# A DiT block on one core: the setup rebuilt, with one transfer per packed weight on two queues and the low halves of w1 and w2 on GpSimd

### What is the reference?

```python
mod = swish(c) @ w_mod + b_mod
sh_msa, sc_msa, g_msa, sh_mlp, sc_mlp, g_mlp = split(mod, 6)
xn = ln(x) * (1 + sc_msa) + sh_msa
q, k, v = heads(xn @ w_qkv + b_qkv)
q, k = ln(q) * g_q, ln(k) * g_k
o = softmax(q @ k.T * HD ** -0.5) @ v
x = x + g_msa * (o @ w_proj + b_proj)
xn2 = ln(x) * (1 + sc_mlp) + sh_mlp
x = x + g_mlp * (gelu(xn2 @ w1 + b1) @ w2 + b2)
```

### What does the change do?

The host packs each weight with its repeated tail rows and its bias, so that one transfer brings it. The transfers are issued by two engines, SyncE and ScalarE. VectorE normalises sequence 0 before it waits for weights; w_qkv is centred, rounded and split tile by tile, and its v columns get their low half on GpSimd. ScalarE takes over the first modulation. The gate products move ahead of the projections and the second set of modulation columns behind them. ScalarE rounds w2 in three pieces between the reads of sequence 0, and GpSimd does the low halves of w1 (in two parts) and of w2, then the reciprocal root for sequence 1 (`ln_power(0, 1)`). Memsets move from VectorE to GpSimd.

```diff
-        mod_bank = (5, 3)
+        mod_bank = (5, 6)
+        gate_bank = (3, 5)
...
             sp.dma_start(cond[:, :, :], condT.rearrange("(k p) b -> p k b", p=KM)).then_inc(s_cond, 16)
+            sp.dma_start(x_ln[:, :, :], x_seqs[0]).then_inc(s_x, 16)
+            sp.dma_start(raw_w[:, :, W_QKV:W_QKV + 3 * H], qkv_rows).then_inc(s_qkvraw, 16)
             for i, g in enumerate((g_q, g_k)):
                 sp.dma_start(g_both[:, i, :], row(g).broadcast_to((P, HD))).then_inc(s_g, 16)
-            sp.dma_start(x_ln[:, :, :], x_seqs[0]).then_inc(s_x, 16)
...
+            sp.dma_start(raw_mod[0:KMP, :, 2 * H:NMOD], mod_rest).then_inc(s_modrest, 16)
+            sp.dma_start(raw_w[:, :, W_1:W_1 + MLP], w1_rows).then_inc(s_w1raw, 16)
...
+            nc.gpsimd.memset(mod_all[:, :, :, :], 0.0).then_inc(s_fixed, 1)
+            nc.gpsimd.memset(b2_rows[:, :].bitcast(F32), 0.0).then_inc(s_fixed, 1)
+            nc.gpsimd.memset(ones_r[:, :].bitcast(F32), 1.0).then_inc(s_fixed, 1)
             pool.wait_ge(s_const, 2)
             ln_power(0, 0)
-            proj, mlp, low = slice(W_PROJ, W_PROJ + H), slice(W_1, W_1 + MLP), slice(2 * TAIL, STACK)
+            nc.gpsimd.memset(v_ext[:, :, :, HD + 1:VW], 0.0).then_inc(s_fixed, 1)
+            nc.gpsimd.memset(v_ext[:, :, :, HD:HD + 1], 1.0).then_inc(s_fixed, 1)
...
+            v_cols, proj, mlp, low = slice(QK, 3 * H), slice(W_PROJ, W_PROJ + H), slice(W_1, W_1 + MLP), slice(2 * TAIL, STACK)
+            pool.wait_ge(s_vhi, 1)
+            nc.gpsimd.tensor_tensor(w_lo[:, :, v_cols], raw_w[:, 0:2, v_cols], w_hi[:, :, v_cols], ALU.subtract).then_inc(s_wv, 1)
             pool.wait_ge(s_projhi, 1)
-            nc.gpsimd.tensor_tensor(w_lo[:, :, proj], raw_w[:, 0:2, proj], w_hi[:, :, proj], ALU.subtract).then_inc(s_low, 1)
-            pool.wait_ge(s_low, 1)
+            nc.gpsimd.tensor_tensor(w_lo[:, :, proj], raw_w[:, 0:2, proj], w_hi[:, :, proj], ALU.subtract).then_inc(s_wproj, 1)
+            pool.wait_ge(s_wv, 1)
+            pool.wait_ge(s_wproj, 1)
             nc.gpsimd.tensor_tensor(w_tail[low, proj], raw_w[low, 2, proj], w_tail[low, proj], ALU.subtract).then_inc(s_wproj, 1)
-            pool.wait_ge(s_wproj, 1)
-            pool.wait_ge(s_w1hi, 1)
-            nc.gpsimd.tensor_tensor(w_lo[:, :, mlp], raw_w[:, 0:2, mlp], w_hi[:, :, mlp], ALU.subtract).then_inc(s_w1, 1)
+            pool.wait_ge(s_wproj, 2)
             pool.wait_ge(s_gain, 1)
             for t in range(TILES):
                 qk_gain(0, t)
+                pool.wait_ge(s_w1hi, 1)
+                nc.gpsimd.tensor_tensor(w_lo[:, t, mlp], raw_w[:, t, mlp], w_hi[:, t, mlp], ALU.subtract).then_inc(s_w1, 1)
+            pool.wait_ge(s_w2hi, 4)
+            nc.gpsimd.tensor_tensor(w2_lo[:, :, :], raw_w2, w2_hi[:, :, :], ALU.subtract).then_inc(s_w2, 1)
+            pool.wait_ge(s_w1, 2)
+            pool.wait_ge(s_w2, 1)
+            nc.gpsimd.tensor_tensor(b2_rows[0:2, :], gate2[0:2, :], b2_rows[0:2, :], ALU.subtract).then_inc(s_w2, 1)
+            pool.wait_ge(s_w2, 2)
             ln_power(0, 1)
...
+            pe.wait_ge(s_fixed, 1)
             mod_columns(mod_bank[0], 0)
             pe.wait_ge(s_ident, 1)
             for j in range(3):
                 ln_transpose(0, 0, j)
             pe.wait_ge(s_modrest, 16)
-            mod_columns(mod_bank[1], 1)
-            pe.wait_ge(s_wqkv, 1)
-            qkv(0, 0)
-            pe.wait_ge(s_mod, 2)
-            qkv(0, 1)
+            pe.wait_ge(s_mod, 1)
             for i, kind in enumerate((2, 5)):
-                last = mod_product(psum[0:SEQS, 6 + i, 0:H], lambda k, rows: silu[0:rows, k, :],
+                last = mod_product(psum[0:SEQS, gate_bank[i], 0:H], lambda k, rows: silu[0:rows, k, :],
                                    lambda k, rows: raw_mod[0:rows, k, kind * H:(kind + 1) * H])
             last.then_inc(s_gatemm, 1)
-            pe.wait_ge(s_gate, 1)
+            pe.wait_ge(s_wv, 1)
+            pe.wait_ge(s_wqkv, 3)
+            qkv(0, 0)
+            pe.wait_ge(s_gate, 2)
+            qkv(0, 1)
             pe.wait_ge(s_xv[0], 3)
+            mod_columns(mod_bank[1], 1)
+            pe.wait_ge(s_mod, 2)
             pe.wait_ge(s_const, 2)
             for n in range(4):
...
+            act.dma_start(raw_mod[0:KMP, :, 0:2 * H], mod_msa).then_inc(s_modraw, 16)
...
-                act.wait_ge(s_raw, 96)
+                act.wait_ge(s_raw, 16)
                 nc.scalar.activation(w_hi[:, :, cols], raw_w[:, 0:2, cols], ACT.Copy)
                 nc.scalar.activation(w_tail[0:TAIL3 + 1, cols], raw_w[0:TAIL3 + 1, 2, cols], ACT.Copy).then_inc(s_hi, 1)
+            def round_w2(part):
+                f = slice(part * FT // 3, (part + 1) * FT // 3)
+                act.wait_ge(s_w2raw, 32)
+                nc.scalar.activation(w2_hi[:, f, :], raw_w2[:, f, :], ACT.Copy).then_inc(s_w2hi, 1)
+            act.dma_start(raw_w[:, :, W_PROJ:W_PROJ + H], proj_rows).then_inc(s_projraw, 16)
+            act.dma_start(raw_w2, w2_rows).then_inc(s_w2raw, 16)
+            act.dma_start(gate2[0:2, :], b2).then_inc(s_w2raw, 16)
             act.wait_ge(s_bias0, 1)
+            round_weights(QK, H, s_qkvraw, s_vhi)
+            qk = slice(0, QK)
+            for k in range(2):
+                act.wait_ge(s_centred, k + 1)
+                nc.scalar.activation(w_hi[:, k, qk], raw_w[:, k, qk], ACT.Copy).then_inc(s_qkhi, 1)
+            act.wait_ge(s_centred, 3)
+            nc.scalar.activation(w_tail[0:TAIL3 + 1, qk], raw_w[0:TAIL3 + 1, 2, qk], ACT.Copy).then_inc(s_qkhi, 1)
+            for j in range(3):
+                modulate(0, 0, j)
             round_weights(W_PROJ, H, s_projraw, s_projhi)
-            act.wait_ge(s_centred, 1)
-            round_weights(W_QKV, 3 * H, s_qkvraw, s_qkvhi)
+            act.wait_ge(s_gatemm, 1)
+            for i in range(2):
+                nc.scalar.activation(gate_rows[:, i, :], psum[0:SEQS, gate_bank[i], 0:H], ACT.Copy).then_inc(s_gate, 1)
+            qkv_read(0, 0)
             round_weights(W_1, MLP, s_w1raw, s_w1hi)
-            act.wait_ge(s_w2raw, 48)
-            act.wait_ge(s_const, 2)
-            nc.scalar.activation(w2_hi[:, :, :], raw_w2, ACT.Copy)
-            nc.scalar.activation(b2_rows[0:1, :], gate2[0:1, :], ACT.Copy).then_inc(s_w2hi, 1)
-            qkv_read(0, 0)
             qkv_read(0, 1)
             qk_high(0, 0)
-            act.wait_ge(s_gatemm, 1)
-            nc.scalar.activation(gate_rows[:, :, :], psum[0:SEQS, 6:8, 0:H], ACT.Copy).then_inc(s_gate, 1)
+            round_w2(0)
             q_read(0, 0)
             qk_high(0, 1)
+            round_w2(1)
             q_read(0, 1)
             q_read(0, 2)
-            for s in (s_wproj, s_w1, s_w1tail, s_w2):
-                act.wait_ge(s, 1)
+            round_w2(2)
+            act.wait_ge(s_fixed, 2)
+            nc.scalar.activation(b2_rows[0:1, :], gate2[0:1, :], ACT.Copy).then_inc(s_w2hi, 1)
+            for s, n in ((s_wproj, 2), (s_w1, 2), (s_w1tail, 1)):
+                act.wait_ge(s, n)
...
+            nc.vector.memset(table_in[:, :], 0.0)
             nc.vector.memset(w_tail[TAIL3:STACK, :].bitcast(F32), 0.0).then_inc(s_bias0, 1)
...
             dve.wait_ge(s_setup, done)
             nc.vector.tensor_tensor(silu[0:KM, :, :], cond_tanh[:, :, :], cond[:, :, :], ALU.mult).then_inc(s_silu, 1)
+            dve.wait_ge(s_x, 16)
+            ln_statistics(0, 0, x_ln)
+            ln_variance((0, 0))
+            normalise(0, 0, x_ln)
+            dve.wait_ge(s_qkvraw, 16)
+            rows_of = (P, P, STACK)
+            for k, rows in enumerate(rows_of):
+                step(nc.vector.tensor_reduce(col_mean[0:rows, k, :], heads(raw_w[0:rows, k, 0:QK]), AX.X, ALU.add))
+            summed = done - 3
+            for k, rows in enumerate(rows_of):
+                dve.wait_ge(s_setup, summed + k + 1)
+                nc.vector.scalar_tensor_tensor(
+                    heads(raw_w[0:rows, k, 0:QK]),
+                    col_mean[0:rows, k, :].rearrange("p (h o) -> p h o", o=1).broadcast_to((rows, 2 * NH, HD)), -1.0 / HD,
+                    heads(raw_w[0:rows, k, 0:QK]), ALU.mult, ALU.add).then_inc(s_centred, 1)
+            for k in range(2):
+                dve.wait_ge(s_qkhi, k + 1)
+                nc.vector.tensor_tensor(w_lo[:, k, 0:QK], raw_w[:, k, 0:QK], w_hi[:, k, 0:QK], ALU.subtract).then_inc(s_wqkv, 1)
+            low = slice(2 * TAIL, STACK)
+            dve.wait_ge(s_vhi, 1)
+            dve.wait_ge(s_qkhi, 3)
+            nc.vector.tensor_tensor(w_tail[low, 0:3 * H], raw_w[low, 2, 0:3 * H], w_tail[low, 0:3 * H], ALU.subtract).then_inc(s_wqkv, 1)
...
+            dve.wait_ge(s_fixed, 1)
+            mod_read(0)
+            dve.wait_ge(s_mod, 1)
+            nc.vector.tensor_copy(mod_cur[0][:, :, :], mod_all[:, 0:2, :, 0]).then_inc(s_modc[0], 1)
...
-            dve.wait_ge(s_qkvraw, 96)
...
-            nc.vector.tensor_copy(mod_cur[0][:, :, :], mod_all[:, 0:2, :, 0]).then_inc(s_modc[0], 1)
```

(135 more changed lines are left out.)

### What does the profiler show before the change?

How to read it: one execution, slowest core, us unless ns; L and a number is a source line. 1 busy time by engine, 2 the same in 40 slices (tenths; PEclk the granted TensorE clock), 3 DMA queues, 4 the chain that set the end, 5 groups by cost and what they waited for, 6 DMA issues and landing times.

```text
span 362.6 us, 8201 instructions
## 1 busy us (share of the span) xinstructions
PE 319.7 (88%) x2796; PEld 281.6 (78%) x2796; DVE 275.5 (76%) x776; ACT 201.0 (55%) x326; POOL 71.3 (20%) x156
## 2 busy tenths in 40 slices
PE   0879169937999999999999999999999999879895
PEld 0878056826699969995999599959995999469895
DVE  7696985777789788879887988798879876535522
ACT  1056238335666865686567656774777477733331
POOL 1026010061017001700071007100710071000000
PEclk9999758976999999999999999999999999987999
DMA  6990002001200220012001200120101010100010
GB/s 164 259 343 32 1 3 83 2 0 36 65 3 1 61 74 3 0 59 73 0 0 47 83 0 0 32 98 0 49 0 52 2 49 3 52 2 0 0 51 33
DMA packets 12510, 16.43 MB, mean 45 GB/s; under 512 B 1490, under 2 KB 11190, under 8 KB 12483
## 3 DMA queue, kind: packets, MB, share of 16 engines
q1 hardware_dynamic: 12482, 16.08, 15.2%
HBM read 13.69 MB, written 2.38 MB: 44 GB/s over the span
## 4 chain that ended last, share of the span: by engine, by line
PE 69%; DVE 3%; issue 2%; ACT 1%; DVEq 0%; ACTq 0%
PE psum L249 30%; PE psum L532 16%; PE psum L489 7%; PE psum L476 5%; PE psum L457 4%; PE psum L433 2%; PE psum L647 2%; PE psum L502 2%; DVE arena L1049 1%; PE psum L528 1%; ACT arena L722 0%; DVE xs_lo_mlp L914 0%; ACT arena L763 0%; PE psum L503 0%; DVE arena L1011 0%
## 5 line engine op out<-in xcount | busy, mean ns | idle before, releaser
L763 ACT ACTIVATE arena<-psum 128x1024 f32<-128x1024 f32 x64 | 61.7, 1024 | 9.0 <-PE psum L476 8.2
L778 ACT ACTIVATE arena<-psum 128x512 f32<-128x512 f32 (+1 forms) x40 | 22.1, 553 | 50.3 <-PE psum L249 50.2
L370 POOL TENSOR_TENSOR arena<-arena,gain 128x288 f32<-128x288 f32 x16 | 12.2, 761 | 192.0 <-DVE arena L967 192.0
L1041 DVE TENSOR_TENSOR hid_lo<-arena,hid_hi 128x512 fp32r<-128x512 f32 (+1 forms) x40 | 25.7, 643 | 30.0 <-ACT hid_hi L778 30.0
L457 PE MATMUL psum<-ident_r,qk_stack 128*128 128x128 f32 x256 | 29.8, 264 | 17.9 <-DVE qk_stack L978 12.0
L532 PE MATMUL psum<-w_hi,hid_hi 128*128 128x288 f32 x144 | 44.9, 312 | 0.0
L532 PE MATMUL psum<-w_lo,hid_hi 128*128 128x288 f32 x144 | 42.8, 297 | 0.0
L457 PEld LDWEIGHTS psum<-ident_r,qk_stack 128*128 128x128 f32 x256 | 27.1, 150 | 20.2 <-ACT gate_rows L801 8.4
L532 PE MATMUL psum<-w_hi,hid_lo 128*128 128x288 f32 x144 | 42.7, 297 | 0.0
L489 PE MATMUL psum<-arena,v_ext 128*32 128x256 f32 x512 | 34.5, 387 | 0.3 <-ACT arena L763 0.3
L476 PE MATMUL psum<-qT,kT 55*128 55x256 f32 x256 | 29.4, 330 | 2.7 <-DVE arena L1049 1.4
(11 more groups left out here) (142 smaller groups left out, 793.2 us busy)
## 6 DMA issues: line engine op xcount, KB each, us to landing
x_ln<-in_x SPq DMA_DIRECT2D x8, 288.0 KB, 2.9
arena<-in_x SPq DMA_DIRECT2D x8, 288.0 KB, 3.0
out<-arena SPq DMA_DIRECT2D x8, 288.0 KB, 2.2
arena<-in_w_mod SPq DMA_DIRECT2D x1, 1296.0 KB, 12.5
arena<-in_w SPq DMA_DIRECT2D x1, 1296.0 KB
arena<-in_w SPq DMA_DIRECT2D x1, 1152.0 KB
arena<-gate_scratch SPq DMA_DIRECT2D x8, 144.0 KB, 3.5
gate<-gate_scratch SPq DMA_DIRECT2D x8, 144.0 KB, 3.0
```

Source lines behind the costliest of these rows:

```text
L370: nc.gpsimd.tensor_tensor(q_gained[:, t, :].rearrange("p (h d) -> p h d", d=HD), qk_norm[:, t, 0:H].rearrange("p (h d) -> p h d", d=HD), g ...
L763: nc.scalar.activation(prob[:, u % 4, :].rearrange("p (c n) -> p c n", c=2), psum[:, score_bank(u):score_bank(u) + 2, :], ACT.Exp).then_in ...
L778: last = nc.scalar.activation(dst[:, i % 2, 0:n], psum[:, hidden_bank[i % 2], 0:n], ACT.Gelu_apprx_tanh)
L1041: nc.vector.tensor_tensor(hid_lo[:, i % 2, 0:n], hidden[:, i % 2, 0:n], hid_hi[:, i % 2, 0:n], ALU.subtract).then_inc(s_hs, 1)
```

### How fast was the old version?

| | us |
|---|---|
| time, median of 3 runs (lowest to highest) | 366.93 (365.09 to 366.98) |
| span of the profiled execution (its own time is not listed apart) | 362.6 |
| PE busy | 319.7 (88%) |
| DVE busy | 275.5 (76%) |
| ACT busy | 201.0 (55%) |
| POOL busy | 71.3 (20%) |

### What did the forecast say?

Three element-wise engines in series were taken to bound the kernel in setup, with only the first exponential's start counting. A shorter front and longer end summed to 3 to 6 us later: 366.93 plus 4.3 makes 371.2 us, range 366.3 to 374.3.

### Faster or slower?

Change in run time: +2.9%.

The changed kernel takes 377.26 us (median of 4 runs, 374.08 to 378.56); the kernel before took 366.95 (median of 4) beside it. The ratio is 1.0293, 95% interval 1.0238 to 1.0347.

A forecast was written before the change was run, and what follows sets the result against it.

The forecast's parts named there:

- the root queues behind w2's low half on GpSimd: Setup, end: sequence 1's reciprocal root comes after w2's low half on GpSimd, ready at 53.5 to 56.5 us, against 50.62.
- w1's tail now precedes the first exponential: Setup, end: ScalarE also awaits w1's tail split, 1.36 us, before its first exponential.
- GpSimd's subtractions hold VectorE: Setup: VectorE seems held while GpSimd subtracts, w1's halves falling into its root chain; hence the middle or more of 57.5 to 60.5.
- Bias row, root, normalisation with last reads, and tail: Setup, end: pieces before the first exponential, put at 0.8, 0.7, 2.4 and 1.36 us.
- should bring that first transpose to about 38 to 41 us: Setup, front: the first transpose of stacked heads, at 45.13 us before, was to come 4 to 7 us earlier.
- the start of w2's subtraction, put at 45 to 48: Setup: GpSimd's w2 work waits for ScalarE's last rounding piece of w2, expected at about 45 to 48 us.
- the first exponential came at 57.49 (put at 57.5 to 60.5): End of setup: the first exponential was forecast at 57.5 to 60.5 us, against 54.54 before.
- the delay of the first exponential, put at 3 to 6 us: End of setup: the forecast's sum, 3 to 6 us later, carried over to the kernel's time as 4.3.
- From the first exponential on I take everything as unchanged: After setup: nothing was expected to change, so only the first exponential's start counted.
- 7.0 us for w2 on GpSimd: Setup, end: w2's low half on GpSimd, about 7.0 us for 2592 columns, from 6.26 for 2304.
- the 6.14 us that the move was to take off VectorE: Setup, front: w2's low half stood 6.14 us on VectorE between the projections and the first variance; moving it shortens the front.

### Why the kernel got slower, and where the prediction failed

**The main cause** is that w2's low half moved from VectorE to GpSimd, in front of the reciprocal root that sequence 1's normalisation needs, and through it the first exponential of the attention. With that subtraction and its bias row back on VectorE, and all else as changed, the kernel took 367.01 us, against 377.26 with the move, timed apart from it, and 366.46 for the kernel before beside it (ratio 0.9972, 95% interval 0.9924 to 1.0020). The first exponential came at 54.60 us, as before (54.54), and not at 63.47; 1.1 us of this difference is an earlier front in that profile (first head transpose at 44.48 instead of 45.58).

The move costs in two ways that the runs show, and a third cost stands behind them.

- The queue. The root stands behind 5.66 us of subtraction and 0.78 of bias row on GpSimd.
- The hold. GpSimd's subtraction keeps VectorE from some of its instructions between SBUF operands. With the root put ahead of the subtraction, the root was ready at 50.40, but one normalisation instruction of 0.31 us lasted 5.73, until the subtraction ended, and the kernel still took 373.08. The Trainium skill, page "SBUF — State Buffer", section "Who interferes with whom", says that a VectorE instruction in a mode that uses both of its ports, which `tensor_scalar` can be, contends with GpSimd for one port pair, and that the one that comes second "fully blocks" for the whole instruction of the other. The trace agrees: the held instruction is a `tensor_scalar`, and the two end at 57.74 and 57.69.
- The clock. From the first exponential to the first projection of pass 0 the kernel took 10.90 us instead of 7.58, at a granted clock of 0.50 (1.2 of 2.4 GHz) from 60 to 70 us. With extra matmuls that kept TensorE busy through its 7.4 us wait, the first exponential stayed at 63.62, the clock was 1.00, and the stretch took 7.44. That the move causes the low clock is not shown: it was 0.50 from 45 to 55 us, before the wait, too, and with w2 back on VectorE the stretch still took 9.61. Nor is the 372.36 us of that kernel its price, since 36 extra matmuls, after which the clock fell again, gave 372.99 with an earlier front.

**Where the expected gain went.** The rest of the change does shorten setup, but the gate products, put ahead of the projections, wait for the rest of w_mod, which lands at 24.4 us, while the projection's input is ready at 22.2. They then run 5.74 us, against 3.08 in the kernel before, for a reason that no run shows, and the first projection starts at 30.08 instead of 26.97 before the change. With the gate products behind the projections alone, the kernel took 369.75 us and the first head transpose came at 39.60 instead of 45.58. With both edits it took 364.21, 0.7% below the kernel before (ratio 0.9934, interval 0.9897 to 0.9972).

**The prediction, point by point.** It said 371.2 us, range 366.3 to 374.3; measured 377.26.

- Right: slower, since the root queues behind w2's low half on GpSimd and w1's tail now precedes the first exponential; and that GpSimd's subtractions hold VectorE. Bias row, root, normalisation with last reads, and tail were put at 0.8, 0.7, 2.4 and 1.36 us and took 0.78, 0.70, 2.4 and 1.35.
- Wrong, and the step that failed first, "should bring that first transpose to about 38 to 41 us": it took the gate products' place ahead of the projections for a gain and left out the transfer that they wait for. The transpose came at 45.58, and the start of w2's subtraction, put at 45 to 48, at 52.12. With the gate products behind, these were 39.60 and 46.15, inside the ranges, the first exponential came at 57.49 (put at 57.5 to 60.5), and the time, 369.75, lay inside the predicted range. The late front thus mis-sized the delay of the first exponential, put at 3 to 6 us and measured at 8.93.
- Wrong, the step "From the first exponential on I take everything as unchanged": the 7.58 us from the first exponential to the first projection of pass 0 became 10.90. With TensorE kept busy, and so at full clock, they were 7.44; what decides when the clock comes back stays open.
- Off in size: 7.0 us for w2 on GpSimd, from 6.26 us for 2304 columns. It took 5.66. That row of before began 1.25 us before VectorE's subtraction of w1's tail ended (28.93 against 30.18); without these 1.25 it is 2.17 ns a column, and 5.66 for 2592 is 2.18, so the duration most likely had a hold inside it. The same holds for the 6.14 us that the move was to take off VectorE: the same subtraction put back on VectorE, with GpSimd quiet, took 2.86, and the 6.14 overlapped GpSimd's by 3.42.

**Still open.** The span grew by 13.7 us between the two profiles, while the first projection of pass 0 is 12.25 later; no run follows the 1.45 that are left, and the difference of the medians is 10.3. The profile of the kernel before, at 362.6, is of one of its fastest executions: its spans beside the edits ran from 362.3 to 367.2 us.

### What carries over to other kernels?

Work that is moved to an idle engine also moves into that engine's queue: look up which small results stand behind it there, and which engine they release. Between VectorE and GpSimd a move can be no overlap at all, because the long instruction can hold the other engine; place it where the other engine works from PSUM or has nothing to do. When a program is reordered, check when each operand lands, not only whether its engine is free, and read the granted clock of the stretch behind a wait of TensorE before that stretch is taken as unchanged.
